# Conditioning matrix of seven of eight sequences applied on GpSimd to token rows, output sum made in place

**Profile.** How to read it: one execution, slowest core, us unless ns; L and a number is a source line. 1 busy time by engine, 2 the same in 40 slices (tenths; PEclk the granted TensorE clock), 3 DMA queues, 4 the chain that set the end, 5 groups by cost and what they waited for, 6 DMA issues and landing times.

```text
span 2014.5 us, 28044 instructions
## 1 busy us (share of the span) xinstructions
PE 1792.8 (89%) x8545; PEld 1025.7 (51%) x8546; DVE 1065.3 (53%) x2878; ACT 906.6 (45%) x2177; POOL 176.3 (9%) x289
## 2 busy tenths in 40 slices
PE   4877999479989998989898989898989899999987
PEld 2364888245555554545554545454545454555542
DVE  3545333256565646455656474556564746555542
ACT  1201333145545545445555454455554545464632
POOL 5003431301020002000200020002000000000000
PEclk9856999789999999989999999899999999999998
DMA  7602444201010011000100110001001000000000
GB/s 227 222 29 74 122 123 100 89 11 32 1 32 1 1 32 32 22 13 1 33 1 1 32 32 22 13 1 32 1 1 33 11 22 1 1 1 1 1 21 11
DMA packets 58933, 72.19 MB, mean 36 GB/s; under 512 B 16596, under 2 KB 44712, under 8 KB 58664
## 3 DMA queue, kind: packets, MB, share of 16 engines
q1 hardware_dynamic: 50552, 59.69, 9.4%
q0 software_dynamic: 5376, 10.76, 2.2%
q10 hardware_dynamic: 2864, 0.01, 0.1%
HBM read 50.51 MB, written 19.92 MB: 35 GB/s over the span
## 4 chain that ended last, share of the span: by engine, by line
PE 62%; issue 7%; DVE 7%; ACT 4%; POOL 0%; DMA 0%; DVEq 0%; ACTq 0%; POOLq 0%
PE pj L1405 15%; PE pj L1317 15%; PE pj L1411 8%; PE sc L1340 5%; PE ob L1366 4%; PE pt L1351 4%; PE pj L1383 3%; PE pj L1325 2%; PE pj L1307 2%; DVE ssum L1588 1%; ACT prob L1475 1%; PE pj L1375 1%; PE pj L1389 1%; ACT qksq L1451 1%; DVE x1tok L1569 1%
## 5 line engine op out<-in xcount | busy, mean ns | idle before, releaser
L1475 ACT ACTIVATE prob<-prob,nm 128x256 f32<-128x256 f32 (+1 forms) x512 | 240.0, 470 | 333.6 <-DVE nm L1611 333.6
L1317 PE MATMUL pj<-wqkv,xT 128*128 128x512 f32 x768 | 351.1, 607 | 0.7 <-issue 0.7
L1405 PE MATMUL pj<-xsq,w 128*128 128x512 f32 (+1 forms) x704 | 318.2, 601 | 4.8 <-DVE xsq L1651 2.9
L1317 PEld LDWEIGHTS pj<-wqkv,xT 128*128 128x128 f32 x768 | 144.2, 193 | 178.6 <-issue 177.0
L1405 PEld LDWEIGHTS pj<-xsq,w 128*128 128x128 f32 (+1 forms) x704 | 127.6, 188 | 156.1 <-issue 150.4
L1611 DVE CUSTOM_DVE_ANT_0 prob<-sc,mask 128x256 f32<-128x256 f32 (+1 forms) x512 | 169.9, 386 | 61.0 <-issue 59.1
L1411 PE MATMUL pj<-hid,w 128*128 128x512 f32 (+2 forms) x384 | 176.5, 601 | 0.8 <-DVE hid L1660 0.8
L1366 PE MATMUL ob<-pT,vv 128*64 128x128 f32 x1792 | 125.0, 286 | 46.9 <-DVE pT L1238 41.6
L1579 DVE TENSOR_TENSOR direct<-qkraw,tabs 128x1024 f32<-128x1024 f32 x64 | 78.4, 1224 | 158.0 <-ACT qkraw L1446 158.0
L1351 PE MATMUL pt<-ident,prob 128*128 128x128 f32 x896 | 142.5, 288 | 12.5 <-ACT prob L1475 6.2
L1340 PE MATMUL sc<-kT,qT 64*128 64x256 f32 (+1 forms) x1024 | 142.9, 381 | 10.2 <-issue 9.4
(11 more groups left out here) (274 smaller groups left out, 2259.7 us busy)
## 6 DMA issues: line engine op xcount, KB each, us to landing
w1x<-w_folded SPq DMA_DIRECT2D x72, 128.0 KB
slots_y<-yt SPq DMA_DIRECT2D x36, 256.0 KB, 2.2
x1tok<-in_x_dram SPq DMA_DIRECT2D x10, 512.0 KB, 6.1
w1m<-in_L_ffn_w_dram SPq DMA_DIRECT2D x8, 512.0 KB, 6.9
w2m<-in_L_ffn_w_dram SPq DMA_DIRECT2D x8, 512.0 KB, 8.5
x_after_moe<-x1tok SPq DMA_DIRECT2D x8, 512.0 KB, 2.6
x1out<-x_after_moe SPq DMA_DIRECT2D x8, 512.0 KB, 4.8
out_dram<-outt SPq DMA_DIRECT2D x8, 512.0 KB, 3.3
```

The costliest lines, as they stand in the source:

```text
L1317: mm = pe.matmul(o[:, :], xs(s, c, w * P, P), wqkv[:, l, c, k * INNER:(k + 1) * INNER], start=(c == 0), stop=(c == DC - 1))
L1405: mm = pe.matmul(o[0:P if j == NJ - 1 else HJ[j], :], cols, h[:, c, :], start=(c == 0), stop=(c == DC - 1))
L1475: ins = a.activation(prob[:, g % 4, hh, 0:n], prob[:, g % 4, hh, 0:n], ACT.Exp, bias=nm[:, g % 4, hh:hh + 1], scale=-1.0, accum_out=rs[:, ...
```

**Timings so far.**

| what | value |
|---|---|
| median of 3 runs | 2014.38 us (2010.87 to 2018.33) |
| the profiled execution | 2016.26 us, span 2014.5 us |
| PE busy over the span | 1792.8 us (89%) |
| DVE / ACT / POOL busy over the span | 1065.3 (53%) / 906.6 (45%) / 176.3 us (9%) |
| chain that ended last | PE 62%, issue 7%, DVE 7%, ACT 4% |
| first transposes of a sequence | 381.6 us |
| 390 to 450 us | PE busy 42.07 of 60 us, DVE 31.90, granted clock 0.83 |
| 520 to 1700 us | PE busy 1095.9 of 1180 us (93%), DVE 674.6, ACT 600.3, POOL 52.1, granted clock 0.97 to 0.99 |

**Reference program.**

```python
x = x + _L0_ffn_ref(_L0_cond_ref(x, ...), L0_ffn_router_w, L0_ffn_w1, L0_ffn_w2)
x = x + _L1_ffn_ref(_L1_cond_ref(x, cond_256, L1_cond_q_right, L1_cond_spectral_gate), ...)

def _L1_cond_ref(x, q_left, q_right, spectral_gate):
    x_quat = x.reshape(B, T, 4, quat_dim)                  # quat_dim = 64
    x_filtered = ifft(fft(x_quat, axis=1) * spectral_gate).real
    ...
    x_right = hamilton(x_filtered, q_right_conj)
    x_rotated = hamilton(q_left_n, x_right)                # 4 x 4 numbers for each of 64 channels
    return x_rotated.reshape(B, T, d_model)
```

**Change tried.** For each sequence but the first, the step `spin` comes ahead of `load`, and `rotate` is gone. In `spin` GpSimd multiplies the token rows (features along the free axis) with the sixteen diagonals of `rot`, kept once on all partitions in `rot_row`: four products of 128 partitions x 1024 elements (one input part of 64 features for all four output parts) and three sums, into `spun`, which lies in the place of `x1T`. The scratch for two of the products is `yg`, the place of the gathered expert rows. `load` then transposes `spun`, and ScalarE copies the banks straight into `xT`. The load takes three banks instead of two, the third for the second half of the last transposes. `rot_row` is made once ahead of the first sequence by four multiplies and two VectorE operations. The output sum goes into `x1out` itself; the next reload of `x1out` waits for the store. In the opening section the list places are 32, 32, 33 and 37 as before, now for pick, pick, spin and load.

```diff
+def turned_load_steps(s):
+    return [dict(kind="spin", s=s), dict(kind="load", s=s)]
 def pick_steps(s):
...
+def load_banks(s):
+    whole = [(c, 0, NW) for c in range(DC)]
+    return whole if s == 0 else whole[:-1] + [(DC - 1, 0, NW // 2), (DC - 1, NW // 2, NW)]
 def number(steps, c):
...
         kind, s = st["kind"], st["s"]
-        st["use"] = c.take("use", USES.get(kind, 0))
+        st["banks"] = load_banks(s) if kind == "load" else None
+        st["use"] = c.take("use", len(st["banks"]) if kind == "load" else USES.get(kind, 0))
         if kind in ("qkv", "rope", "norm", "turn", "turn_r", "rr", "fin"):
...
         st["ffn"] = c.take("ffn", kind == "down" and st["c"] == DC - 1)
+        st["spin"] = c.take("spin", kind == "spin")
         st["load"] = c.take("load", kind == "load")
+        st["turned"] = st["spin"] > 0
         st["pick"] = c.take("pick", kind == "pick" and st["k"] == TOP - 1)
         st["outs"] = c.take("outs", kind == "out")
-        for what in ("qkv", "turn", "turn_r", "wo", "gate", "value", "load"):
+        for what in ("qkv", "turn", "turn_r", "wo", "gate", "value", "load", "read"):
             st[what + "_use"] = c.n.get("last_" + what)
...
         if kind in USES:
-            c.n["last_" + kind] = st["use"] + USES[kind] - 1
-        if kind in ("rotate", "down"):
+            c.n["last_" + kind] = c.n["use"] - 1
+        if kind in ("rotate", "load"):
+            c.n["last_read"] = c.n["last_" + kind]
+        if kind in ("rotate", "load", "down"):
             c.n[f"last_x{s}"] = c.n["last_" + kind]
...
     first = number(pick_steps(0) + load_steps(0) + window_start(0, 0, 0)
-                   + section((0, 0), (1, 0), None, pick_steps(1) + load_steps(1), LOAD_AT), c)
+                   + section((0, 0), (1, 0), None, pick_steps(1) + turned_load_steps(1), LOAD_AT), c)
     start = dict(c.n)
...
                 + section((0, 1), (1, 1), (1, 0), picks + ffn_steps(1, 0), [0] * len(picks) + ffn_at))
-    third = section((1, 1), (0, 0), (0, 1), ffn_steps(0, 1) + out_steps(0) + load_steps(0), ffn_at + tail_at)
-    fourth = section((0, 0), (1, 0), (1, 1), pick_steps(1) + ffn_steps(1, 1) + out_steps(1) + load_steps(1),
+    third = section((1, 1), (0, 0), (0, 1), ffn_steps(0, 1) + out_steps(0) + turned_load_steps(0), ffn_at + tail_at)
+    fourth = section((0, 0), (1, 0), (1, 1), pick_steps(1) + ffn_steps(1, 1) + out_steps(1) + turned_load_steps(1),
                      [0] * TOP + ffn_at + tail_at)
...
     per = {k: c.n[k] - start.get(k, 0) for k in c.n if not k.startswith("last_")}
-    for what in ("qkv", "turn", "turn_r"):
+    for what in ("qkv", "turn", "turn_r", "read"):
         assert c.n["last_" + what] - start["last_" + what] == per["use"], what
...
             x1out = sb("x1out", [P, NW, D])
-            outt = sb("outt", [P, NW, D])
             x1T = sb("x1T", [P, DC, T])
+            rot_row = sb("rot_row", [P, 4, 4, K])
+            spun = x1T[:, :, :].rearrange("p c t -> p (c t)").rearrange("p (w o k) -> p w o k", w=NW, o=4)
+            part_spun = [yg[:, j * NW:(j + 1) * NW, :].rearrange("p w (o k) -> p w o k", o=4) for j in range(2)]
             raw = sb("qkraw", [P, 2, 2, INNER])
...
             rows_ready = sem("rows_ready")
+            rot_full = sem("rot_full")
+            rot_ready = sem("rot_ready")
+            spun_ready = sem("spun_ready")
             kept = sem("kept")
...
             saved = sem("saved")
+            SPINS = 7
...
                                 fetch_again(0)
-                        elif st["kind"] == "load" and st["load"] % 2 == 0:
-                            wait_full(sp, st["use"] + 1, i)
+                        elif st["kind"] == "rotate":
+                            wait_full(sp, st["load_use"], i)
+                            fetch(1)
+                        elif st["kind"] == "load" and st["turned"] and st["load"] % 2 == 0:
+                            sp.wait_ge(spun_ready, at(st["load"], i, LOADS, SPINS))
                             fetch(i * 2 + (st["load"] + 1))
...
                             wait_taken(sp, st["use"] + NW - 1, i)
-                            sp.dma_start(out[i * 2 + st["outs"]].rearrange("(w p) d -> p w d", p=P), outt[:, :, :]
+                            sp.dma_start(out[i * 2 + st["outs"]].rearrange("(w p) d -> p w d", p=P), x1out[:, :, :]
                                          ).then_inc(saved, 16)
                             if not last_out:
+                                sp.wait_ge(saved, at(st["outs"], i, OUTS, 16, 16))
                                 fetch_again(i * 2 + (st["outs"] + 1))
...
-                        wait_full(sp, body[0]["use"] - 1, i)
+                        sp.wait_ge(spun_ready, at(1, i, LOADS, SPINS))
                         fetch(i * 2 + 2)
...
                         one(st, ITER - 1, last_out=st["outs"] == OUTS - 1)
-                    sp.wait_ge(saved, 16 * (B + 1))
+                    sp.wait_ge(saved, 16 * B)
...
                         if kind == "load":
-                            pe.wait_ge(kept, at(st["load"], i, LOADS, 16, 16)) if st["load"] else pe.wait_ge(
-                                mixed, NW)
-                            for c in range(DC):
-                                o = bank(u + c, i)
-                                for k in range(NW):
-                                    mm = pe.transpose(o[:, k * P:(k + 1) * P], x1tok[:, k, c * P:(c + 1) * P],
+                            if st["turned"]:
+                                pe.wait_ge(spun_ready, at(st["load"], i, LOADS, SPINS))
+                                src = spun.rearrange("p w o k -> p w (o k)")
+                            else:
+                                pe.wait_ge(mixed, NW)
+                                src = x1tok
+                            for n_, (c, w0, w1_) in enumerate(st["banks"]):
+                                o = bank(u + n_, i)
+                                for k in range(w0, w1_):
+                                    mm = pe.transpose(o[:, k * P:(k + 1) * P], src[:, k, c * P:(c + 1) * P],
                                                       ident[:, :])
...
                                 mm.then_inc(proj_full, 1)
+                    for m in range(4):
+                        r = slice(m % 2 * K, m % 2 * K + K)
+                        mm = pe.matmul(sc[m % 2][:, m // 2, :], mean_w[r, :], rot[r, m // 2, :], start=True, stop=True)
+                        mm.then_inc(rot_full, 1)
+                    pe.wait_ge(rot_ready, DC)
                     walk(pe, one)
...
                         l, w = st.get("l"), st.get("w")
-                        if kind in ("load", "rotate"):
+                        if kind == "load":
+                            for n_, (c, w0, w1_) in enumerate(st["banks"]):
+                                o = wait_full(a, u + n_, i)
+                                t0, t1 = w0 * P, w1_ * P
+                                dst = xT[s][:, c, 1 + t0:1 + t1] if st["turned"] else x1T[:, c, t0:t1]
+                                a.copy(dst, o[:, t0:t1]).then_inc(proj_taken[(u + n_) % NP], 1)
+                        elif kind == "rotate":
                             for c in range(DC):
                                 o = wait_full(a, u + c, i)
-                                dst = x1T[:, c, :] if kind == "load" else xT[s][:, c, 1:T + 1]
-                                a.copy(dst, o[:, :]).then_inc(proj_taken[(u + c) % NP], 1)
+                                a.copy(xT[s][:, c, 1:T + 1], o[:, :]).then_inc(proj_taken[(u + c) % NP], 1)
                         elif kind == "qkv":
...
                                 ).then_inc(picked, 16)
+                        elif kind == "spin":
+                            n = [0]
+                            def part(j, m):
+                                ins = pool.tensor_tensor(
+                                    part_spun[j - 1] if j else spun,
+                                    x1tok[:, :, m * K:(m + 1) * K].unsqueeze(2).to_broadcast([P, NW, 4, K]),
+                                    rot_row[:, m, :, :].unsqueeze(1).to_broadcast([P, NW, 4, K]), ALU.mult)
+                                ins.then_inc(spun_ready, 1)
+                                n[0] += 1
+                            def add(j):
+                                pool.tensor_tensor(spun, spun, part_spun[j - 1], ALU.add).then_inc(spun_ready, 1)
+                                n[0] += 1
+                            def settle():
+                                pool.wait_ge(spun_ready, at(st["load"], i, LOADS, SPINS, n[0] - SPINS))
+                            pool.wait_ge(rot_ready, DC)
+                            pool.wait_ge(mixed, at(st["load"], i, LOADS, NW, NW))
+                            wait_full(pool, st["read_use"], i)
+                            part(0, 0)
+                            part(1, 1)
+                            part(2, 2)
+                            settle()
```

(17 more changed lines are left out.)

**Effect.** The kernel now needs 2.8% more time.

The changed kernel takes 2070.63 us (median of 8 runs, 2068.56 to 2072.99); the kernel before took 2014.06 us beside it (8 runs, 2010.87 to 2019.91). The ratio is 1.0277, with a 95% interval of 1.0263 to 1.029. The change costs 57 us.

A forecast was written before the change was run, and what follows sets the result against it. The prediction took TensorE to bound most of the sequence stage. From 2014.4 us it took 34 (multiplies) and 7 (waits), and added 14 (opening stall) and 18 (contention): 2005 us, 8 in 10 between 1984 and 2026.

The forecast's parts named there:

- The bound: Sequence stage: TensorE, busy 93% of 520 to 1700 us, bounds it; work it drops is worth nearly its duration.
- 34 us of multiplies: Rotation on TensorE: seven of eight sequences' multiplies go, 56 x 0.6 = 34 us saved.
- 7 us of waiting: Rotation's waits for the copies into x1T, 12.2 us in all: most goes, say 7 us saved.
- The output sum in place costs nothing: Output sum: in place it delays only a reload wanted about 100 us later, so it costs nothing.
- 2.3 us for one GpSimd operation: Spin: each 128x1024 GpSimd operation estimated at 2.3 us, 16 to 18 us a sequence.
- The stall in the opening: 14 us: Opening section: products end near 468 at the earliest, TensorE stalls about 14 us, once.
- The sign of contention: Old trace: GpSimd's 128x8 sum, needing about 0.4 us, took 2.18 beside VectorE's two-input SBUF operations; the reverse was expected too.
- 3 us of TensorE for each of the six later spins, 18 us in all: Six later spins: VectorE's rope operations wait for GpSimd's, costing TensorE 3 us each, 18 us.
- the strongest way to slower: Whole spin: GpSimd and VectorE alternate, each rope operation waits 2 us, TensorE loses 8 us per spin; about 2035 us.
- five operations were counted: Each window: five VectorE rope operations that can wait for a 2.3 us GpSimd operation, on the chain to q and k.

**Why the prediction was wrong.**

Forecast were 2005 us with a range of 1984 to 2026; measured were 2070.63. The main cause of the outcome is that GpSimd's products and VectorE's rope operations (those that apply the position tables to q and k) hold each other up, on the chain that TensorE waits for: the six windows in which GpSimd turns a sequence's rows lost 11.6 us each, 69.8 in all, and TensorE's idle time before the transposes of q and k went from 13.0 to 70.5 us. With GpSimd's operations added to the old kernel and their results unused, it took 2090.98 us against 2011.28. With those of the six later sequences replaced by fills, which read nothing from SBUF but one element, the changed kernel took 2005.07 us against 2011.28.

Point by point:

- **The bound.** That TensorE bounds the stage, and that what counts are its new waits, was right, but for the clock: behind such a wait the next work ran at a lower granted clock, which the forecast had not priced.
- **What is removed: 34 us of multiplies and 7 us of waiting.** Too high. 592 ns is the record of one multiply, but the records overlap: the eight of a sequence took 3.60 us together. The 12.2 us of waiting added up the idle times of TensorE's multiplies (5.3 us) and weight loads (7.0 us) before the same copies; 5.3 us in seven waits is 0.8 us each. That makes 4.4 us a rotation, where 41 / 7 = 5.9 were counted, and 4.3 or 4.4 us is what each of the six windows gained that had held a rotation; the windows outside the opening and without a spin gained 29.8 us in all.
- **The output sum in place costs nothing.** The traces agree: VectorE's sums take 418 ns and wait 4.5 us in all, before and after.
- **2.3 us for one GpSimd operation.** Right: 2.34 us where nothing holds it.
- **The stall in the opening: 14 us.** Too low. TensorE waited 18.04 us, because the products were held as well and ended near 472.7, not 468. With the opening's rotation gone the forecast comes to 14 - 5.9 = 8 us there, and the opening lost 14.9. With pick and products one window earlier the wait fell to 4.0 us, and the kernel took 52.2 us more than the kernel before beside it instead of 56.6.
- **The sign of contention.** It was weaker as read than as it stands in the trace. GpSimd's sum over 128x8 was said to need about 0.4 us, which is a mean that includes the held one; in the five later sequences it took 0.20 us, so it had been held for 2 us.
- **The step that failed: 3 us of TensorE for each of the six later spins, 18 us in all.** It was 11.6 each, 69.8 in all, and these 52 us are most of the 66 us by which the forecast missed; of the rest 7 are the opening's, 5 the rotations' and 2 lie at the start, where the code is the same as in runs that differ by -1.1 to +1.2 us. The mechanism was the one named, but the 3 us were taken without a working, and even the branch that was called the strongest way to slower (8 us a spin, 2035 us) was too small. Three things were mis-sized, as the trace of one such window shows. First, the two engines take turns as long as both have work: of the seven rope operations in a row, six were held, all but the reduction. Second, five operations were counted, the large ones with two inputs; the operation on 128x16 before the norm, 0.17 us by itself, took 2.31 us. The six are 10.8 us longer together. Third, neither the slack nor the clock was counted. In the old kernel the last rope operation ended at 589.3 and the transposes began at 590.3 us, so there was 1 us to give, and TensorE then stood 9.6 us and ran the next 5.5 us at a granted clock of 0.57, which cost another 2 us.

The old trace had much of what was needed. It showed GpSimd's sum over 128x8 held by VectorE's products, and the time between the last rope operation and the transposes. Six operations of the chain, each behind one of 2.3 us on the other engine, make 14 us, less 1 us of slack: an estimated bound of 13 us on the wait of a spin, where 9.6 were measured. That the operation on 128x16 would be among the six, and what the clock would add, the old trace did not show.

That the hold-up costs through the chain is plain in the trace of each such window, where TensorE waits for the last held operation. That it costs by the chain alone, and not by its amount wherever it falls, is shown less firmly, by moving the products. Started behind the rope of their window, they held the feed-forward's normalisation instead (1496 for 692 ns, 1284 for 749), and the kernel took 2038.83 us against 2011.28: 7.4 us held and 6.5 us lost a spin, which fits both. Started one window later, they met one product of 64x512; each of the windows lost 1.4 us and the next gave it back, and the kernel took 1998.8 us against 2012.99 for the kernel before beside it. So the idea of the change does save time, once the products fall where VectorE has few operations with two SBUF inputs: 14 us, where the forecast's sum without its 18 us of contention has 27. That this comes near the 2005 us forecast is luck. How a collision of many microseconds off the chain would end was not measured, since that place has few.

**What to carry to other kernels.**

An idle GpSimd is not free for elementwise work beside a busy VectorE. List the VectorE operations that fall into its time, count those that read two tensors from SBUF (and scalar operations and copies from SBUF to SBUF, small ones too), give each of them at most the duration of one GpSimd operation, and compare the sum with the slack of the chain they are on. Here such a bound was 13 us for a wait of 9.6 us. Then choose where the work starts by a wait, not by its place in the list: an engine with nothing else to do starts as soon as its data are there, here beside the rope operations.

**What the runs showed of the hardware.**

- The price was not bound to the size of the held operation: 128x16 took 2.31 us for 0.17, 128x1024 2.84 for 1.23. The reduction from SBUF (1217 ns) and the masked scores, which read PSUM and a mask in SBUF (385 ns), were never held, in any run. The Trainium skill, "SBUF — State Buffer", section "Who interferes with whom", has the reduction among those that never contend, and copies and scalar operations in a mode with two ports among those that can. The records agree: besides the scalar operation on 128x16, a copy of 128x512 from SBUF to SBUF, 427 ns alone, took 2.33 us where GpSimd's products met it. Which mode they ran in no record shows.
- Fills by GpSimd, 1804 ns for 128x2048, left the rope products at 1224 ns but not the operation on 128x16 (1.90 or 0.51 us for 0.17 in the six windows with fills).
- TensorE's granted clock fell during a wait of 9.6 us: it was 1.00 from 604.0 to 607.3 us, 0.71 over the wait, 0.50 from 616.9 to 619.0 us, and 1.00 again from 622.4 to 630.0 us.
